# Weight codes as 16 bit halves, unpacked by wide operations in the place of the low weights

## The diff under test

The host hands over the codes as 16 bit halves of the words, arranged so that every partition gets the half that it needs; nothing is shifted by partition or packed on the chip. For the last three blocks of inner channels the order of the channels is changed so that a nibble's place is the same over 96 partitions, or over the other 32. The nibbles are put in place by four operations on 2816 columns for gate and up, and by eight for down, straight into the memory of the low weights; ScalarE's addition and VectorE's mask work there in place, and the low product is written over them, so it waits for the high product. ScalarE multiplies the scales by their power of two in place before it rounds them to the high part, and GpSimd, not VectorE, subtracts to get the low part, once before its second mixing step and once after the low product of the first piece. Nothing else of the program is changed.

```diff
-            sp.dma_start(gp_i, gu_pack).then_inc(s["gate_up_codes_loaded"], 16)
+            sp.dma_start(gu_u, gu_pack).then_inc(s["gate_up_codes_loaded"], 16)
...
-            sp.dma_start(dp_i, dn_pack).then_inc(s["down_codes_loaded"], 16)
+            sp.dma_start(dn_u, dn_pack).then_inc(s["down_codes_loaded"], 16)
...
             def low_product(i):
-                _, nt, n, (_, sb_, cols), (_, lo), _ = unpack[i]
-                g.wait_ge(s["value_masked"], i + 1)
+                _, (_, scales, _), (_, lo) = unpack[i]
+                g.wait_ge(s["weights_high"], i + 1)
                 g.wait_ge(s["scales_low"], 1 if i < PAIRS else 2)
-                g.tensor_tensor(lo, value(i), factor(i, sb_), ALU.mult).then_inc(s["weights_low"], 1)
+                g.tensor_tensor(lo, value(i), factor(i, scales), ALU.mult).then_inc(s["weights_low"], 1)
 
             exponentials(0)
+            g.wait_ge(s["scales_high"], 1)
+            g.tensor_tensor(gu_b, gs_h, gu_a, ALU.subtract).then_inc(s["scales_low"], 1)
             for k in range(1, 7):
                 slot(k)
                 if k >= 2:
                     low_product(k - 2)
+                if k == 2:
+                    g.wait_ge(s["scales_high"], 2)
+                    g.tensor_tensor(dn_b, ds_h, dn_a, ALU.subtract).then_inc(s["scales_low"], 1)
...
-            def compact(n, dst, src, waits):
-
-                a.wait_ge(s["words_shifted"], waits)
-                if n == 1:
-                    a.wait_ge(s["words_packed"], 1)
-                a.activation(dst, src.bitcast(u16)[:, ::2], ACT.Copy).then_inc(s["words_packed"], 1)
+            def scale_parts(n, scales, high, factor):
+
+                a.wait_ge(s[("gate_up_scales_loaded", "down_scales_loaded")[n]], 16)
+                a.activation(scales, scales, ACT.Copy, scale=factor).then_inc(s["scales_raised"], 1)
+                a.wait_ge(s["scales_raised"], n + 1)
+                a.activation(high, scales, ACT.Copy).then_inc(s["scales_high"], 1)
 
             def sign_carry(i):
 
-                n = unpack[i][1] * unpack[i][2]
-                a.wait_ge(s["code_placed"], unpack[i][5])
-                a.activation(code[i % NBUF][:, 0:n], code[i % NBUF][:, 0:n], ACT.Copy, bias=float(0x7000)).then_inc(s["sign_carried"], 1)
+                a.wait_ge(s["code_placed"], CODES_GU if i < PAIRS else CODES_GU + CODES_DN)
+                a.activation(bits(i), bits(i), ACT.Copy, bias=float(0x7000)).then_inc(s["sign_carried"], 1)
...
             a.wait_ge(s["mixing_scales_ready"], 3)
             slot(0)
-            compact(0, gu_u, gp_i, 1)
-            a.wait_ge(s["gate_up_scales_loaded"], 16)
-            a.activation(gu_a, gs_h, ACT.Copy, scale=4096.0).then_inc(s["scales_high"], 1)
+            scale_parts(0, gs_h, gu_a, 4096.0)
             sign_carry(0)
             slot(1)
...
                 if k == 2:
-                    compact(1, dn_u, dp_i, 3)
+                    scale_parts(1, ds_h, dn_a, 16384.0)
                 if k == 3:
-                    a.wait_ge(s["words_packed"], 2)
-                    a.wait_ge(s["down_scales_loaded"], 16)
-                    a.activation(dn_a, ds_h, ACT.Copy, scale=16384.0).then_inc(s["scales_high"], 1)
...
-            def code_bits(i):
-
-                tiles, nt, n, _, _, _ = unpack[i]
-                if i >= PAIRS:
-                    v.wait_ge(s["words_packed"], 2)
-                if i >= NBUF:
-                    v.wait_ge(s["weights_low"], i - NBUF + 1)
-                    v.wait_ge(s["weights_high"], i - NBUF + 1)
-                for m, (src, shift) in enumerate(tiles):
-                    left = 9 - shift
-                    nc.vector.tensor_scalar(code[i % NBUF][:, m * n:(m + 1) * n], src, abs(left), 0x1E00,
-                                            ALU.logical_shift_left if left > 0 else ALU.logical_shift_right,
-                                            ALU.bitwise_and).then_inc(s["code_placed"], 1)
+            def code_bits(dst, src, m):
+
+                left = 9 - 4 * m
+                nc.vector.tensor_scalar(dst.bitcast(u16), src, abs(left), 0x1E00,
+                                        ALU.logical_shift_left if left > 0 else ALU.logical_shift_right,
+                                        ALU.bitwise_and).then_inc(s["code_placed"], 1)
+
+            def gate_up_codes():
+
+                v.wait_ge(s["gate_up_codes_loaded"], 16)
+                for m in range(CT):
+                    code_bits(wg_lo[:, m, :], gu_u, m)
+
+            def down_codes():
+
+                v.wait_ge(s["down_codes_loaded"], 16)
+                full = wd_lo[:, 0:CT * FULL, :].rearrange("p (i m) n -> p i m n", m=CT)
+                for m in range(CT):
+                    code_bits(full[:, :, m, :], dn_u[:, 0:FULL * C].rearrange("p (i n) -> p i n", i=FULL), m)
+                rest = dn_u[:, FULL * C:].rearrange("p (t n) -> p t n", t=REST)
+                for t in range(REST):
+                    code_bits(wd_lo[0:WHOLE, CT * FULL + t, :], rest[0:WHOLE, t, :], t)
+                code_bits(wd_lo[WHOLE:P, CT * FULL:PAIRS, :], rest[WHOLE:P, :, :], REST)
...
             slot(0)
-            v.wait_ge(s["shifts_set"], 2)
-            v.wait_ge(s["gate_up_codes_loaded"], 16)
-            nc.vector.tensor_scalar(gp_i, gp_i, shq[:, 1:2], None, ALU.logical_shift_right).then_inc(s["words_shifted"], 1)
+            gate_up_codes()
             exponentials(1)
             own_weight(0)
-            v.wait_ge(s["words_packed"], 1)
-            code_bits(0)
             weigh_and_divide(0, None)
             scans(1)
-            v.wait_ge(s["gate_up_scales_loaded"], 16)
-            v.wait_ge(s["scales_high"], 1)
-            nc.vector.scalar_tensor_tensor(gu_b, gs_h, 4096.0, gu_a, ALU.mult, ALU.subtract).then_inc(s["scales_low"], 1)
-            v.wait_ge(s["down_codes_loaded"], 16)
-            nc.vector.tensor_scalar(dp_i[:, 0:FULL * C], dp_i[:, 0:FULL * C], shq[:, 1:2], None, ALU.logical_shift_right).then_inc(s["words_shifted"], 1)
-            nc.vector.tensor_scalar(dp_i[:, FULL * C:], dp_i[:, FULL * C:], shq[:, 2:3], None, ALU.logical_shift_right).then_inc(s["words_shifted"], 1)
+            down_codes()
             for k in range(2, 7):
                 if fresh[k]:
                     exponentials(shares[k])
-                code_bits(k - 1)
                 own_weight(k - 1)
                 products(k - 2)
...
-                if k == 5:
-                    v.wait_ge(s["scales_high"], 2)
-                    nc.vector.scalar_tensor_tensor(dn_b, ds_h, 16384.0, dn_a, ALU.mult, ALU.subtract).then_inc(s["scales_low"], 1)
...
                         for i in unpack_with(j):
-                            if i + 1 < len(unpack):
-                                code_bits(i + 1)
                             products(i)
```

More of the change, by code:

```diff
@@ L19 @@
 REST = PAIRS - 4 * FULL
+WHOLE = 32 * REST
 BIG = float(2.0 ** 126)
@@ L137, in build_program @@
         stat = sb("stat", [P, 9, TC], f32)
-        shq = sb("shq", [P, 3], i32)
+        shq = sb("shq", [P, 1], i32)
         junk = sb("junk", [P, 2, C], bf16)
@@ L152, in build_program @@
         z_w = z[:, TC:NCH, :].rearrange("p a b -> p (a b)")
-        z_i, z_u = z_w.bitcast(i32), z_w.bitcast(u16)
+        z_u = z_w.bitcast(u16)
         DN = (FULL + REST) * C
[L155 to L161, removed]
+        dn_u = z_u[:, 0:DN]
+        dn_a = z_u[:, DN:2 * DN].bitcast(bf16)
+        dn_b = z_u[:, 2 * DN:3 * DN].bitcast(bf16)
         hh = h_hi[:, :, :].rearrange("p a b -> p (a b)")
@@ L193, in build_program @@
                  "half_set scales_high scales_low weights_high weights_low cond_summed cond_tanh_ready "
-                 "decay_scale_ready rate_exp_ready mixing_scales_ready shifts_set words_shifted "
-                 "words_packed code_placed sign_carried value_masked slopes_summed slope_signs_ready "
+                 "decay_scale_ready rate_exp_ready mixing_scales_ready scales_raised "
+                 "code_placed sign_carried value_masked slopes_summed slope_signs_ready "
                  "slope_diagonal_ready slope_signs_spread slope_signs_copied ranks_ready ranges_started "
@@ L223, in build_program @@
             cols = slice(2 * P * j, 2 * P * (j + 1))
-            unpack.append(([(gu_u[:, cols], 4 * m) for m in range(CT)], CT, 2 * P, (gu_a, gu_b, cols),
-                           (wg_hi[:, :, cols], wg_lo[:, :, cols])))
+            unpack.append((CT, (gu_a, gu_b, cols), (wg_hi[:, :, cols], wg_lo[:, :, cols])))
         for i in range(FULL):
@@ L228, in build_program @@
                 cols, tiles = slice(C * i, C * (i + 1)), slice(CT * i + m, CT * i + m + 2)
-                unpack.append(([(dn_u[:, cols], 4 * m), (dn_u[:, cols], 4 * m + 4)], 2, C, (dn_a, dn_b, cols),
-                               (wd_hi[:, tiles, :], wd_lo[:, tiles, :])))
+                unpack.append((2, (dn_a, dn_b, cols), (wd_hi[:, tiles, :], wd_lo[:, tiles, :])))
         for t, n in ((0, 2), (2, 1)):
```

(37 more changed lines are left out.)

## What the kernel has to compute

```python
w = packed_i32.astype(jnp.uint32)                 # [out, in/8], 8 codes in a word
shifts = jnp.arange(8, dtype=jnp.uint32) * 4
nib = w[:, :, None] >> shifts & jnp.uint32(15)
vals = _FP4_LUT[nib.astype(jnp.int32)].reshape(out_f, in_p * 8)   # 0 .. 6 and their negatives
s_full = jnp.repeat(scales_f16.astype(jnp.float32).T, group_size, axis=1)
return vals * s_full
...
gate_up = jnp.einsum('bsh,oh->bso', x, w_gu)      # h = 512, o = 2 * 1408
h = jax.nn.silu(gate) * up
y = jnp.einsum('bsi,hi->bsh', h, w_down)          # i = 1408, h = 512
y = y / jnp.sqrt(jnp.mean(y * y, axis=-1, keepdims=True) + 1e-6)
x = x + y
```

## Baseline

| what | value |
|---|---|
| time, median of 3 (lowest to highest) | 652.41 us (652.09 to 653.45) |
| profiled execution: time, span | 652.96 us, 651.2 us |
| busy over the span: VectorE, TensorE, GpSimd, ScalarE | 526.5, 411.4, 339.9, 309.1 us |
| VectorE busy from 20 to 60 us, 60 to 112 us, 112 to 160 us, 160 to 205 us | 35.39, 51.48, 47.23, 43.47 us |
| GpSimd busy in the same stretches | 18.81, 35.04, 32.78, 30.24 us |
| ScalarE busy in the same stretches | 25.06, 21.12, 23.37, 23.23 us |

### One profiled run, no edit

How to read it: one execution, slowest core, us unless ns; L and a number is a source line. 1 busy time by engine, 2 the same in 40 slices (tenths; PEclk the granted TensorE clock), 3 DMA queues, 4 the chain that set the end, 5 groups by cost and what they waited for, 6 DMA issues and landing times.

```text
span 651.2 us, 5800 instructions
## 1 busy us (share of the span) xinstructions
PE 411.4 (63%) x1731; PEld 178.3 (27%) x1731; DVE 526.5 (81%) x787; ACT 309.1 (47%) x590; POOL 339.9 (52%) x278
## 2 busy tenths in 40 slices
PE   0000046448686776976879779868897999995200
PEld 0000012113332332432334334323343445442100
DVE  3799999999999988598789877988898586124886
ACT  2647334444464475355545753534557434336104
POOL 2346485767666664274437644634566442235227
PEclk9999997778797989888779799778897999999555
DMA  7500000200002301000000010000000300000004
GB/s 272 225 17 16 17 17 17 82 0 16 2 16 77 134 17 64 1 17 18 1 16 17 0 65 13 5 16 0 1 1 18 117 1 1 0 18 17 0 1 99
DMA packets 12783, 23.25 MB, mean 36 GB/s; under 512 B 2960, under 2 KB 3152, under 8 KB 12496
## 3 DMA queue, kind: packets, MB, share of 16 engines
q1 hardware_dynamic: 11312, 22.85, 9.6%
q0 software_dynamic: 1440, 0.04, 0.6%
HBM read 18.65 MB, written 4.24 MB: 35 GB/s over the span
## 4 chain that ended last, share of the span: by engine, by line
DVE 49%; PE 26%; issue 16%; ACT 4%; POOL 3%; DMA 1%; POOLq 0%; SPq 0%; DVEq 0%; ACTq 0%
DVE F L927 11%; DVE G L934 9%; PE ps L766 6%; PE ps L768 5%; PE ps L767 5%; DVE ps L951 3%; DVE F L943 3%; PE ps L853 3%; PE ps L854 2%; DVE z L894 2%; PE ps L855 2%; POOL out L509 2%; DVE Tg L1186 2%; DVE xs L1133 2%; DVE ps L979 1%
## 5 line engine op out<-in xcount | busy, mean ns | idle before, releaser
L766 PE MATMUL ps<-base_hi,wg_hi 128*128 128x512 f16 x352 | 149.3, 424 | 109.1 <-DVE Tg L1186 81.4
L767 PE MATMUL ps<-base_lo,wg_hi 128*128 128x512 f16 x352 | 148.9, 423 | 0.0
L768 PE MATMUL ps<-base_hi,wg_lo 128*128 128x512 f16 x352 | 148.6, 422 | 0.0
L488 POOL TENSOR_TENSOR h_lo<-Tg,h_hi 128x512 f16<-128x512 f32 x44 | 51.5, 1170 | 146.5 <-ACT h_hi L719 146.4
L766 PEld LDWEIGHTS ps<-base_hi,wg_hi 128*128 128x128 f16 x352 | 37.0, 105 | 167.0 <-DVE Tg L1186 91.8
L853 PE MATMUL ps<-wd_hi,h_hi 128*128 128x512 f16 x176 | 70.2, 399 | 15.4 <-DVE xf L1095 14.3
L934 DVE TENSOR_TENSOR_SCAN G<-ps,F 128x512 f32<-128x512 f32 x64 | 78.9, 1275 | 1.1
L854 PE MATMUL ps<-wd_lo,h_hi 128*128 128x512 bf16 x176 | 69.8, 397 | 0.0
L855 PE MATMUL ps<-wd_hi,h_lo 128*128 128x512 f16 x176 | 69.5, 395 | 0.0
L719 ACT ACTIVATE h_hi<-Tg 128x512 f16<-128x512 f32 x44 | 27.6, 628 | 87.0 <-DVE Tg L1190 87.0
L407 POOL TENSOR_TENSOR EU<-G,F 128x512 f32<-128x512 f32 x32 | 40.6, 1270 | 29.0 <-ACT F L558 29.0
(11 more groups left out here) (168 smaller groups left out, 864.1 us busy)
## 6 DMA issues: line engine op xcount, KB each, us to landing
kbuf<-in_kT SPq DMA_DIRECT2D x20, 256.0 KB, 3.0
xTb<-in_xT SPq DMA_DIRECT2D x4, 1024.0 KB, 6.6
z<-in_x SPq DMA_DIRECT2D x4, 1024.0 KB, 9.5
out<-z SPq DMA_DIRECT2D x16, 256.0 KB, 2.7
z<-in_gu_pack SPq DMA_DIRECT2D x1, 1408.0 KB, 7.9
z<-in_dn_pack SPq DMA_DIRECT2D x1, 1280.0 KB, 14.4
xf<-in_gu_scale SPq DMA_DIRECT2D x1, 704.0 KB, 9.2
h_hi<-in_dn_scale SPq DMA_DIRECT2D x1, 640.0 KB, 15.2
```

Of the source, the lines that this page charges most:

```text
L488: g.tensor_tensor(h_lo[:, j, :], Tg[:, j % 2, :], h_hi[:, j, :], ALU.subtract).then_inc(s["hidden_low"], 1)
L766: nc.tensor.matmul(dst, wg_hi[:, m, cols], base_hi[:, m, :], start=(m == 0), stop=False)
L767: nc.tensor.matmul(dst, wg_hi[:, m, cols], base_lo[:, m, :], start=False, stop=False)
L768: return nc.tensor.matmul(dst, wg_lo[:, m, cols], base_hi[:, m, :], start=False, stop=(m == CT - 1))
```

## Expected

VectorE sets the order up to about 200 us: 26.4 us removed less 4.4 us added is net 22 us; minus 5 us of delay passed on and 4 us for GpSimd's low scales leaves 13 us, so 639.5 us, range 632 to 647 us.

## Measured

Change in run time: -2.9%.

| | before | after |
|---|---|---|
| median (lowest to highest) | 652.25 us (648.63 to 653.45, 4 runs) | 632.38 us (631.02 to 633.45, 4 runs) |
| ratio to before, 95% interval | | 0.9713 (0.9678 to 0.9748) |
| profiled execution: time, span | 652.96 us, 651.2 us | 631.02 us, 629.3 us |
| busy: VectorE, TensorE, GpSimd, ScalarE | 526.5, 411.4, 339.9, 309.1 us | 505.9, 402.3, 345.0, 308.8 us |

The kernel is faster by 19.9 us in the medians, 2.9%. VectorE's busy time fell by 20.6 us, nearly the same amount. Its idle time hardly changed: 124.7 us before, 123.4 us after.

What follows compares the result with a forecast made beforehand.

Steps and rivals of the forecast that it cites:

- Codes removed and added: On VectorE during unpacking: 44 small gate-up extractions, 15.5 us, leave; four of 2816 columns, about 1.1 us each, 4.4 us, come.
- Shifts of the words, and the wait for ScalarE's packing: On VectorE: gate-up shift of 1.7 us, down shifts of about 1.5 us and a 1.6 us wait for packing all go.
- Delay handed on: Of the 15.5 us of codes, 8.6 us is delay beside GpSimd; about 5 us falls on the next caps and masks.
- Low scales on GpSimd: VectorE loses operations of 3.1 and 3.0 us; GpSimd gains 6.5 and 5.9 us, 4 us of these 12.4 on the path.
- forecast of 13 us: Gain left of the net 22 us on VectorE after 5 us of delay passed on and 4 us of GpSimd's work.
- The outcome named as the way to a slower kernel: All 8.6 us delay and 12.4 us GpSimd work count, low products add some 3 us: about 654 us; chance of slower 0.03.

## Afterwards

### Why the prediction was right in its direction and too small in its amount

The forecast was 639.5 us with a range of 632 to 647 us; 632.38 us lies just inside its lower end. It said that VectorE orders the work while the weights are unpacked, and that what leaves VectorE there moves the end. That holds: VectorE's busy time fell by 20.6 us and the time by 19.9 us, of which 17.75 us had been gained when the unpacking ended (16.05 us by a second profile of the changed kernel).

The main cause of the gain is that the gate-up codes, the operations that put the nibbles in place, left the places between the mixing steps and the net's blocks, where GpSimd works at the same time. With the narrow code operations put back between the steps, and the rest of the change kept, the kernel took 643.24 us, by the ratios to the old kernel 1.8% over the changed one (some 11 us). With the same 44 narrow operations kept together at the start it took 634.46 us. So the place is worth about 9 us. The greater width is worth 2 to 3 us, which the whole times alone do not separate from nothing and the traces show as 2.9 us. The operations are the same: they took 6.0 us of VectorE together at the start, and 15.5 us in between in a run in which the low scales were VectorE's too, as long as in the kernel before. That run, which kept the rest of the change, took 641.98 us against 652.2 us; of these 10 us, 8.1 us go with the shifts and the wait for packing that are gone (3.4 and 1.6 us in the old trace) and with five shorter high products of the down weights (3.1 us). These were not undone one at a time, and the last 2 us stay unassigned.

Term by term:

- Codes removed and added. The forecast took out 15.5 us of gate-up codes and put in 4.4 us; they became 3.3 us, 0.88 us for 2816 columns where I had stretched a 1024-column operation in proportion to 1.1 us. The 44 narrow ones in one place showed what a short operation costs for being one: 2.7 us more for the same columns. The page VectorE: DVE Perf Modes of the Trainium skill, section Side-by-side: where the cycles go for N=2048 bf16, gives about 150 cycles and, in the fastest mode, a quarter cycle for each 16 bit element; 150 + 704 cycles at 0.96 GHz are an estimate of 0.89 us. The 0.88 us measured agree with it.
- Shifts of the words, and the wait for ScalarE's packing: 3.2 us and 1.6 us forecast, 3.4 us of shifts and the 1.6 us of waiting gone. Right.
- Delay handed on. The forecast said that about 5 us of the codes' delay would fall on other operations. The masks (the second masking of the pieces) rose from 7.3 to 13.7 us, but 4.56 us of that is one mask held by GpSimd's new subtraction, so about 2 us was handed on to them. Another 3.6 us was handed on to two high products, which took 2.49 and 2.50 us beside a low product of GpSimd where the old kernel had a group of codes stretched to 2.54 us and a product of 0.69 us. The forecast's 5 us was thus about right; in the products' sum the 3.6 us are hidden.
- High products. This term was missing, and it is the step of the forecast that failed: it counted each operation that it removed and took the rest to keep their length. The high products (each piece times the high part of its scale), not touched, fell by 6.0 us, from 23.3 to 17.3 us. In the old kernel 13 of the 16 full products began behind a GpSimd operation and took 1.5 to 1.7 us; the codes of 0.5 to 0.6 us ahead of them put most of them there. Now 11 of 16 begin first and take 0.69 us. That the cause is not the low product's new wait was shown by adding this wait alone to the old kernel: 649.96 us against 649.16 us, the products as long as before. Putting the gate-up codes back made the gate-up products longer again, 15.0 us instead of 13.0 us, and left the down products, whose codes stayed away, at 4.3 us.
- Low scales on GpSimd. The forecast had 6.1 us saved on VectorE and 4 us lost to GpSimd. The loss was 3.38 us of waiting for ekv, the product that VectorE's second scan reads, 4.56 us in a mask that GpSimd's second subtraction held up, and 0.94 us in the high product behind it, 8.9 us together (the 0.94 us are within the products' 17.3 us above). In a second profile of the same kernel the first subtraction cost 5.3 us in place of the 3.38 us: a VectorE operation of 0.42 us began 0.19 us behind it and took 5.72 us. With both low scales back on VectorE and all else as changed, the kernel took 630.16 us (ratio to the old kernel 0.967, against 0.9713 and 0.9729) and reached the thirteenth mixing step 1.52 and 3.22 us earlier than in the two profiles. This part of the change brings nothing; whether it costs something in the whole time the intervals leave open.

The two errors were of opposite sign. The gain was taken too small by the products' 6.0 us, about 1 us of wide codes and 3 us by which the masks took over less than the 5 us (the 3.6 us handed on to two products are already taken off the 6.0 us); the loss to GpSimd was taken too small by 3.9 us beyond what the products' sum holds already. Together that moves the forecast of 13 us to about 19 us; the traces show 17.75 and 16.05 us by the end of the unpacking, and new short waits, such as 1.2 us of masks for ScalarE, account for the difference in part. The 2 to 4 us left in the medians are about as large as the spread of the old kernel, whose medians on different chips were 649.16 and 652.2 us.

The outcome named as the way to a slower kernel, in which low products that wait for high ones hold up GpSimd's share of the scans, did not show: that wait alone, put into the old kernel, left its time within 1 us. In the changed kernel it was not undone by itself.

### What to carry to other kernels

An operation's price depends on what the neighbouring engine does in that instant: before adding up removed operations, compare equal operations in the timeline (0.41 and 4.97 us for one mask), and look for the engine that runs beside the long ones. Preparatory work that can be done in one block, begun while the other engine is idle, is worth gathering there, even when the column count stays the same. Work handed to an engine with idle time still costs if it stands in that engine's order ahead of something that the full engine waits for, or runs beside the full engine's fast operations; two operations of 3 us on VectorE were no dearer than two of 5 us on a half idle GpSimd.

### What the runs showed of the hardware

- A VectorE operation blocked by GpSimd has no idle time in the profile and no releaser: it is listed as 4.97 us busy, and with the GpSimd operation taken away the same one is 0.41 us. A full VectorE may be partly a waiting VectorE.
- Which of the two pays depends on who starts first, by less than 0.1 us: a VectorE product that started 0.03 us behind GpSimd's operation took 1.67 us, one that started 0.04 us ahead took 0.69 us; one that started 0.37 us ahead stretched GpSimd's from 1.15 to 1.34 us. One program can so run in two ways: in one profile an operation of 0.42 us went ahead of GpSimd's subtraction, in the next it began 0.19 us behind and took 5.72 us.
- VectorE operations right behind one another were not stretched by a GpSimd operation that began in their middle: 44 codes took 6.0 us, and GpSimd's subtraction beside them 8.87 us instead of 5.53 us. In groups of four, between GpSimd's operations, the same codes took 15.5 us and more.
- GpSimd's subtraction of 16 bit numbers took 5.53 us for 2816 columns and 5.02 us for 2560, 1.96 ns a column, against the 2375 ns for 1024 columns from which I had worked out 6.5 and 5.9 us; that mean held delays too, since undisturbed ones took 2.11 us.
